# Updates with reversed orders and norms in three parts, attention's tail rearranged, and the counts shared anew

## What was changed

Four things. In the update, VectorE scales block k + 1 ahead of blending block k (before: block k + 2 behind it), TensorE multiplies block k ahead of transposing block k + 1, and ScalarE applies SiLU to block k ahead of copying the transposed block k + 1. The normalisation goes in three parts (blocks 0 to 4, 5 to 7, 8 and 9) instead of two halves, with four buffers instead of two. In attention's tail, the ends of all but the last three groups are read back from DRAM before the last stores, and those of the last three are copied from the output tiles in SBUF; the exponentials come ahead of the copies of those ends, and the denominators are joined and turned ahead of the sums. In attention's loop, ScalarE's two layers of another part's small network come ahead of the group's output copies. Last, the counts of the stages: 28 to 40 (qkv0), 144 to 140 (tab0), 22 to 14 (att0), 12 to 10 (upd0), 26 to 36 (qkv1), 122 unchanged (tab1), 22 to 16 (att1), 16 to 14 (upd1).

```diff
-COUNTS = {"qkv0": range(0, 28), "tab0": range(28, 172), "att0": range(172, 194), "upd0": range(194, 206),
-          "qkv1": range(206, 232), "tab1": range(232, 354), "att1": range(354, 376), "upd1": range(376, TILES)}
+COUNTS = {"qkv0": range(0, 40), "tab0": range(40, 180), "att0": range(180, 194), "upd0": range(194, 204),
+          "qkv1": range(204, 240), "tab1": range(240, 362), "att1": range(362, 378), "upd1": range(378, TILES)}
...
 # update
-    HALF = n // 2
+    PARTS = (range(0, 5), range(5, 8), range(8, n))
+    NORMS = {6: (0,), 7: (1, 2), 8: (3, 4), 9: (5, 6)}
...
 # update, TensorE
             for k in range(n):
                 kinds = tile_kinds(nc, K, k)
-                if k + 1 < n:
-                    flip_in(k + 1)
...
                 last.then_inc(mapped, 1)
+                if k + 1 < n:
+                    flip_in(k + 1)
...
 # update, ScalarE
             turn_out(0)
             for k in range(n):
+                act.wait_ge(mapped, k + 1)
+                if k >= 2:
+                    act.wait_ge(less, k - 1)
+                nc.scalar.activation(lift[k % 2][:, :, :].rearrange("p j d -> p (j d)"), acc[k % 2][:, :], ACT.Silu).then_inc(lit, 1)
                 if k + 1 < n:
                     turn_out(k + 1)
-                act.wait_ge(mapped, k + 1)
-                if k >= 2:
-                    act.wait_ge(less, k - 1)
-                nc.scalar.activation(lift[k % 2][:, :, :].rearrange("p j d -> p (j d)"), acc[k % 2][:, :], ACT.Silu).then_inc(lit, 1)
-                if k == HALF:
-                    root(0)
-                if k > HALF:
-                    normalise(k - HALF - 1)
-            root(1)
-            for k in range(HALF - 1, n):
+                for r in range(2):
+                    if k == PARTS[r].stop:
+                        root(r)
+                for i in NORMS.get(k, ()):
+                    normalise(i)
+            normalise(PARTS[1].stop - 1)
+            root(2)
+            for k in PARTS[2]:
                 normalise(k)
...
 # update, VectorE
             scale(0)
-            scale(1)
             for k in range(n):
-                if k == HALF + 1:
-                    finish(0)
+                if k + 1 < n:
+                    scale(k + 1)
+                for r in range(2):
+                    if k == PARTS[r].stop + 1:
+                        finish(r)
                 blend(k)
-                if k + 2 < n:
-                    scale(k + 2)
-                if k >= HALF + 2:
-                    grade(k - HALF - 2)
-            grade(HALF - 2)
-            finish(1)
-            for k in range(HALF - 1, n):
+                for i in NORMS.get(k - 1, ()):
+                    grade(i)
+            for k in NORMS[n - 1]:
+                grade(k)
+            finish(2)
+            for k in range(PARTS[1].stop - 1, n):
                 grade(k)
...
 # attention, SyncE behind the last group
             for k in range(RO):
-                sp.wait_ge(stored[k], 16 * len(range(k, G, RO)))
-            sp.wait_ge(shared, G)
+                sp.wait_ge(stored[k], 16 * len(range(k, G - RO, RO)))
+            sp.wait_ge(shared, G - RO)
             for i in range(l + 1):
                 for j in range(J):
-                    sp.dma_start(tails[i][:, j, :, :], ends_d[i][j]).then_inc(tails_in[i], 16)
+                    sp.dma_start(tails[i][0:G - RO, j, :, :], ends_d[i][j][0:G - RO]).then_inc(tails_in[i], 16)
+            for h in range(G - RO, G):
+                sp.wait_ge(copied, copies(h + 1))
+                for i in range(l + 1):
+                    for f, p in enumerate((0, P - 1)):
+                        sp.dma_start(tails[i][h:h + 1, :, f, :], out[h % RO][p:p + 1, :, i * V:i * V + P]).then_inc(tails_in[i], 16)
...
 # attention, TensorE behind the last group
-            pe.wait_ge(joined, 14)
             pe.wait_ge(copied, copies(G))
-            for i in range(2 + l):
+            for i in (1, 0, 2)[:2 + l]:
+                if i == 1:
+                    pe.wait_ge(joined, 11)
+                if i == 0:
+                    pe.wait_ge(joined, 14)
...
 # attention, ScalarE: the copies of the ends, moved behind the four exponentials
-            for i in range(l + 1):
-                for f in range(2):
-                    act.wait_ge(tipped, 2 * i + f + 1)
-                    nc.scalar.activation(edge_sum[i][:, f, :].rearrange("p (g j) -> p j g", j=J),
-                                         pq[f][:, 0:TILES].rearrange("p (j g) -> p j g", j=J), ACT.Copy).then_inc(gathered, 1)
...
 # attention, VectorE behind the last group
-            dve.wait_ge(gathered, 2)
-            join(nc.vector.tensor_tensor(mine, last_sum, share, ALU.mult))
             join(nc.vector.tensor_tensor(less_own, last_den, share, ALU.mult))
-            join(nc.vector.tensor_tensor_scan(run_sum[:, 1:TILES + 1], decay, mine, 0.0, ALU.mult, ALU.add))
             join(nc.vector.tensor_tensor_scan(run_den[:, 1:TILES + 1], decay, less_own, 0.0, ALU.mult, ALU.add))
             dve.wait_ge(lifted, 4)
-            for i, (here, run) in enumerate(((first_sum, run_sum), (first_den, run_den))):
-                nc.vector.tensor_tensor(here, here, own, ALU.mult).then_inc(opened, 1)
...
+            nc.vector.tensor_tensor(first_den, first_den, own, ALU.mult).then_inc(opened, 1)
+            nc.vector.tensor_tensor(less_own, run_den[:, 0:TILES], past, ALU.mult).then_inc(opened, 1)
+            dve.wait_ge(opened, 5)
+            join(nc.vector.tensor_tensor(first_den, first_den, less_own, ALU.add))
+            dve.wait_ge(gathered, 2)
+            join(nc.vector.tensor_tensor(mine, last_sum, share, ALU.mult))
+            join(nc.vector.tensor_tensor_scan(run_sum[:, 1:TILES + 1], decay, mine, 0.0, ALU.mult, ALU.add))
```

More of the change, by code:

```diff
@@ L696, in update @@
         sd, rs, nm = (s.sb(x, [P, SLOTS]) for x in ("sd", "rs", "nm"))
-        norm = [s.sb(f"norm{u}", [P, J, P]) for u in range(2)]
+        norm = [s.sb(f"norm{u}", [P, J, P]) for u in range(4)]
         flip = [s.ps(f"flip{u}") for u in range(2)]
@@ L706, in part, with own, part_of @@
             return slice(k * J, k * J + J)
-        def half(r):
-            return slice(r * HALF * J, (r + 1) * HALF * J)
+        def own(r):
+            return slice(PARTS[r].start * J, PARTS[r].stop * J)
+        def part_of(k):
+            return [r for r in range(3) if k in PARTS[r]][0]
         @block.sync
@@ L775, in normalise @@
             def normalise(k):
-                u = k % 2
-                act.wait_ge(over, 2 * (k // HALF) + 2)
-                if k >= 2:
-                    act.wait_ge(graded, k - 1)
+                u = k % 4
+                act.wait_ge(over, 2 * part_of(k) + 2)
+                if k >= 4:
+                    act.wait_ge(graded, k - 3)
                 for j in range(J):
@@ L786, in root @@
             def root(r):
-                act.wait_ge(summed, HALF * (r + 1))
-                nc.scalar.activation(sd[:, half(r)], mv[:, half(r), 1:2].rearrange("p j o -> p (j o)"), ACT.Sqrt,
+                act.wait_ge(summed, PARTS[r].stop)
+                nc.scalar.activation(sd[:, own(r)], mv[:, own(r), 1:2].rearrange("p j o -> p (j o)"), ACT.Sqrt,
                                      bias=K.eps[:, 0:1]).then_inc(rooted, 1)
@@ L791, in _ @@
             for k in range(n):
-                if k + 1 < n:
-                    turn_out(k + 1)
                 act.wait_ge(mapped, k + 1)
@@ L797, in _ @@
                 nc.scalar.activation(lift[k % 2][:, :, :].rearrange("p j d -> p (j d)"), acc[k % 2][:, :], ACT.Silu).then_inc(lit, 1)
-                if k == HALF:
-                    root(0)
-                if k > HALF:
-                    normalise(k - HALF - 1)
-            root(1)
-            for k in range(HALF - 1, n):
+                if k + 1 < n:
+                    turn_out(k + 1)
+                for r in range(2):
[6 more added lines that the diff above has]
+            for k in PARTS[2]:
                 normalise(k)
@@ L848, in finish @@
                 dve.wait_ge(rooted, r + 1)
-                nc.vector.reciprocal(rs[:, half(r)], sd[:, half(r)]).then_inc(over, 1)
+                nc.vector.reciprocal(rs[:, own(r)], sd[:, own(r)]).then_inc(over, 1)
                 dve.wait_ge(over, 2 * r + 1)
-                nc.vector.scalar_tensor_tensor(nm[:, half(r)], mv[:, half(r), 0:1].rearrange("p j o -> p (j o)"), -1.0, rs[:, half(r)],
+                nc.vector.scalar_tensor_tensor(nm[:, own(r)], mv[:, own(r), 0:1].rearrange("p j o -> p (j o)"), -1.0, rs[:, own(r)],
                                                ALU.mult, ALU.mult).then_inc(over, 1)
             def grade(k):
-                u = k % 2
+                u = k % 4
                 if k == 0:
@@ L864, in _ @@
             scale(0)
-            scale(1)
             for k in range(n):
-                if k == HALF + 1:
-                    finish(0)
-                blend(k)
-                if k + 2 < n:
```

(62 more changed lines are left out.)

## The program it belongs to

```python
def gt_layer(x, ntype, etype, src, dst, Wk, Wq, Wv, Wa, Watt, Wmsg, pri, skip, g, b):
    k = typed_linear(x, ntype, Wk).reshape(n, H, HS)      # q and v alike
    kT = jnp.einsum('nhd,htdo->nhto', k, Watt)
    vT = jnp.einsum('nhd,htdo->nhto', v, Wmsg)
    kw = kT[src, :, etype]
    m = vT[src, :, etype]
    a = jnp.einsum('ehd,ehd->eh', kw, q[dst]) * pri[:, etype].T / SQRT_D
    att = edge_softmax(a, dst, n)
    hag = jax.ops.segment_sum((m * att[:, :, None]).reshape(-1, H * HS), dst, num_segments=n)
    h = jax.nn.silu(typed_linear(hag, ntype, Wa))
    alpha = jax.nn.sigmoid(skip[ntype])[:, None]
    h = h * alpha + x * (1.0 - alpha)
    mu = jnp.mean(h, axis=-1, keepdims=True)
    var = jnp.mean((h - mu) ** 2, axis=-1, keepdims=True)
    return (h - mu) * jax.lax.rsqrt(var + 1e-05) * g + b
```

## Baseline

| stretch of the profiled execution, us | length | PE busy | DVE busy | ACT busy | POOL busy | granted clock |
|---|---|---|---|---|---|---|
| 137 to 203, qkv of layer 0 | 66 | 55.86 | 46.35 | 25.62 | 28.26 | 0.87 |
| 203 to 500, tab of layer 0 | 297 | 237.31 | 129.61 | 118.05 | 231.59 | 0.60 |
| 500 to 1026, att of layer 0, its groups | 526 | 418.36 | 375.40 | 360.87 | 396.72 | 0.91 |
| 1026 to 1057, att of layer 0, its tail | 31 | 4.22 | 11.32 | 6.21 | 13.85 | 0.54 |
| 1057 to 1163, upd of layer 0 | 106 | 30.15 | 56.33 | 34.28 | 60.63 | 0.52 |
| 1163 to 1235, qkv of layer 1 | 72 | 58.74 | 51.58 | 24.84 | 41.29 | 0.78 |
| 2060 to 2091, att of layer 1, its tail | 31 | 6.13 | 13.72 | 6.83 | 13.77 | 0.54 |
| 2091 to 2200, upd of layer 1 and what follows | 109 | 28.22 | 56.41 | 33.50 | 65.72 | 0.55 |

### Profiler output for the unedited kernel

How to read it: one execution, slowest core, us unless ns; L and a number is a source line. 1 busy time by engine, 2 the same in 40 slices (tenths; PEclk the granted TensorE clock), 3 DMA queues, 4 the chain that set the end, 5 groups by cost and what they waited for, 6 DMA issues and landing times. The chain is left out here.

```text
span 3219.7 us, 51259 instructions
## 1 busy us (share of the span) xinstructions
PE 2404.6 (75%) x14692; PEld 1858.3 (58%) x14692; DVE 1988.7 (62%) x4492; ACT 1495.9 (46%) x3057; POOL 2005.4 (62%) x1899
## 2 busy tenths in 40 slices
PE   1678885888886266987588888533868999996887
PEld 1455664776664244665577777433655666554675
DVE  6764445777775365444577777445436888886444
ACT  0133444777775152443355555324444555554444
POOL 5457886777777755887677777673007777775000
PEclk9975667999997575556799999756888999997898
DMA  9959996777765346999699898556626666662753
GB/s 297 239 220 397 387 393 191 204 205 205 205 198 124 91 105 248 399 370 372 192 283 280 278 279 278 151 118 175 209 95 180 192 192 192 192 187 84 248 193 117
DMA packets 510362, 721.74 MB, mean 224 GB/s; under 512 B 123729, under 2 KB 393752, under 8 KB 484228
## 3 DMA queue, kind: packets, MB, share of 16 engines
q1 hardware_dynamic: 223876, 427.67, 38.5%
q0 software_dynamic: 107568, 158.76, 20.1%
q10 hardware_dynamic: 178656, 132.04, 12.8%
HBM read 334.65 MB, written 383.69 MB: 223 GB/s over the span
## 5 line engine op out<-in xcount | busy, mean ns | idle before, releaser
L1714 POOL DMA_INDIRECT att_rows<-table,kvrow x784 | 743.6, 948 | 263.9 <-issue 231.3
L2374 POOL DMA_INDIRECT msg_rows<-rows,msg_src x392 | 394.5, 1006 | 258.6 <-DMA msg_src<-in_src_pt 139.5
L1457 POOL DMA_INDIRECT matrix<-count,place x294 | 461.5, 1570 | 89.4 <-issue 89.4
L1735 PE MATMUL att_pq<-wide,att_near 128*128 x1568 | 335.2, 297 | 160.6 <-DVE att_prod L1957 93.1
L1523 DVE COPY tab_part<-tab_bank 128x512 f32<-128x512 f32 x400 | 257.5, 686 | 316.9 <-DMA table<-tab_part 274.7
L1570 PE MATMUL tab_bank<-wk,tab_kv 32*128 32x256 f32 x1600 | 336.4, 642 | 41.7 <-DVE tab_part L1523 40.2
L1735 PEld LDWEIGHTS att_pq<-wide,att_near 128*128 128x128 f32 x1568 | 252.1, 202 | 185.2 <-issue 183.5
L1542 ACT ACTIVATE tab_part<-tab_bank 128x512 f32<-128x512 f32 x400 | 217.1, 594 | 287.7 <-DMA table<-tab_part 251.1
L1737 PE MATMUL att_pq<-wide,att_far 128*128 x1568 | 317.4, 286 | 0.0
L1570 PE MATMUL tab_bank<-wv,tab_kv 32*128 32x256 f32 x1600 | 308.3, 577 | 0.0
L1570 PEld LDWEIGHTS tab_bank<-wk,tab_kv 32*128 32x128 f32 x1600 | 190.3, 282 | 139.9 <-DVE tab_part L1523 101.0
(11 more groups left out here) (464 smaller groups left out, 5516.0 us busy)
## 6 DMA issues: line engine op xcount, KB each, us to landing
table<-tab_part SPq DMA_DIRECT2D x200, 1024.0 KB
att_sums<-att_out ACTq DMA_DIRECT2D x98, 528.0 KB
gcn_cells<-matrix SPq DMA_DIRECT2D x50, 808.0 KB
att_sums<-att_out ACTq DMA_DIRECT2D x98, 272.0 KB
att_message<-in_ea_rows SPq DMA_DIRECT2D x98, 256.0 KB
msg_hidden<-hidden SPq DMA_DIRECT2D x196, 128.0 KB
sums<-msg_out ACTq DMA_DIRECT2D x98, 256.0 KB, 8.8
nb_cells<-matrix SPq DMA_DIRECT2D x25, 808.0 KB
```

What stands on the lines that cost most here:

```text
L1457: nc.gpsimd.indirect_dma_start(D.matrix, place, K.count[:, col:col + 1], None, compute_op=ALU.add).then_inc(added[b % BLOCKS], 16)
L1714: nc.gpsimd.indirect_dma_start(rows[g % RR][:, j, :], None, D.table, bass.IndirectOffsetOnAxis(ap=K.kvrow[:, t:t + 1], axis=0)).then_inc(r ...
L1735: nc.tensor.matmul(pq[g % 2][:, j * P:(j + 1) * P], near[g % RE][:, j, :], queries[:, bass.ds(window[j], 1), :].rearrange("p t d -> p (t d ...
L2374: nc.gpsimd.indirect_dma_start(rows[g % RR][:, j, :], None, D.rows, bass.IndirectOffsetOnAxis(ap=src[:, t:t + 1], axis=0)).then_inc(rows_i ...
```

## On the chip

Run time went down by 1.7%.

| | median, us | runs | range |
|---|---|---|---|
| kernel before | 3219.0 | 4 | 3216.57 to 3222.59 |
| changed kernel | 3166.26 | 4 | 3161.87 to 3166.7 |

The changed kernel takes 0.9832 of the time of the kernel before (95% interval 0.9815 to 0.9849), 53 us less. Its profiled execution has a span of 3165.0 us, against 3219.7.

What follows compares the result with a forecast made beforehand. The prediction took chains between engines, no engine being full, to bound the update and attention's tail, with gathers pacing the new update loop. Sum: 3219 - 52 (updates) - 16 (tails) + 2 (counts) = 3153 us, 3138 to 3172 in 8 of 10 cases.

Steps and rivals of the forecast that it cites:

- The loop of the update: Update stages of both layers: a turn falls from 7.92 us to about 5.2, the stage from 104 to 77, 26 us off each.
- the four steps between two blends: Update loop: scaling a block, transposing and copying it, multiplying the block before and SiLU; VectorE idles 3.54 us per 7.92 us turn.
- the pace of the gathers: Update loop: four GpSimd gathers a block, 4 x (0.99 + 0.30) = 5.2 us, set the turn, above VectorE's own 4.4 us.
- The same gain in layer 1: Update of layer 1: 26 us saved as in layer 0, 52 us in all.
- GpSimd would be done in time: Update stage: GpSimd's counts, which ended 28.08 us before the stage did, now with ten end just ahead of it.
- Attention's tail: End of attention: early exponentials, denominators' join off the path, last DRAM trip made an SBUF copy; some 8 us per layer, 16 in all.
- the copy from SBUF: Attention's tail: the last trip through DRAM becomes a copy in SBUF, part of some 8 us saved in each layer.
- The counts: Counts moved to the qkv stages: ten more in layer 1 cost 19 us against GpSimd's 22.8 us wait; loss of 1 to 3.
- The other side: Qkv and update stages: counts landing late beside denser traffic become the last wait, gathers land slower; all given back, 3228 us; slower 0.01.

## Review

### Why the prediction was right in its direction and its range, and 13 us too good

The kernel was forecast at 3153 us and took 3166, 53 us less than before instead of 66. The cause is the update's new orders, in which one block's steps run beside another's: they gave 24.5 us in layer 0 and 8.5 in layer 1, and with them alone in the old kernel the two updates fell by 24.2 and 7.1 us. That the total came so near is in part luck. Attention of layer 0 gave 5.5 us by something that the forecast's sum didn't have, and code that didn't change was 6.5 us shorter in the profiled execution; without these two the time would have been about 3178 us, outside the range of 3138 to 3172. The saving is 1.7%, clear of the noise. If only 2% or more is called faster, it is the same, to which the forecast had given 0.03 and not 0.96, though its own range reached down to a saving of 1.5%.

**The loop of the update: right.** It was forecast that the four steps between two blends would run beside another block's blend, that a turn would fall from 7.92 us to the pace of the gathers (5.2), and that a stage would lose 26 us. Update 0 fell from 104.6 to 80.1 us, by 24.5, of which 20.5 lie in the nine turns between its first and its last blend. Its path is the one forecast: the gathers ended 51.6 us into the stage (52 forecast), the last block was taken up 4.3 us later (3), and the rest took 24.2 (22). That a turn took 5.28 us on average, so near to 5.2, is chance in layer 0: VectorE waited 0.70 us for gathers in the loop, its turns took 4.3 to 4.9 us where they carried no normalised blocks and up to 8.5 where they did. In layer 1 the gathers did set the pace of the middle turns, 5.2 to 5.3 us each, with VectorE waiting 0.8 to 0.9 us for them in each. The stage of layer 0 ends with VectorE, as forecast, and GpSimd had nothing left 8.5 us ahead of the end. With the update's part alone in the old kernel it took 80.4, so the update's part needs no help from attention or the counts. The norms in three parts have no share in it: with two halves again, and the orders and four norm buffers kept, the stage took 79.0 us. Those reversed orders are the main cause of the outcome, 33.0 of the 47.4 us that the changed stages gave. The engines' orders were not tried one by one, nor the buffers by themselves.

**The same gain in layer 1: wrong.** 26 us were taken off each update, and this failed for the second. VectorE was done there after 80.7 us, as in layer 0, but the stage lasted 101.2 against 109.7: 8.5 us saved. The step that failed is that the end of VectorE's chain is the end of the stage. What ends it is a wait for stores, or in some runs for the counts themselves, which the last column of counts holds up. Left without counts, that update took 86.6 us; with 14 other columns 85.8; with only the very last column exchanged for another (and all ends of tiles read through DRAM, which alone left 101.5 us), 85.5. The hold-up came along to each stage that got the column: 10.3 us in the table stage, 10.1 and 12.8 us in attention 1. The kernel before had it too, but its VectorE ran to 100.5 us, so most of it lay hidden: the stage ended 9.2 us behind VectorE there, 20.6 in the changed kernel and 4.7 in the one without counts in that stage. The shorter loop brought it to light. The forecast took the counts' cost from GpSimd's issue, 1.88 us each, and that GpSimd would be done in time told nothing of when the adds had landed.

What is special about that column can be read in the kernel: the 50000 edges are filled up to 50176, and its 128 edges are all filling, so they name the same pair. One of them carries the count and the other 127 are sent to cells of 2 bytes that lie side by side. That the adds are slow because they meet in the same few bytes is argued, not shown: a column with 127 spread cells wasn't tried, and no run rules out another property of that column.

**Attention's tail: the sum nearly right by luck, its parts not.** 16 us were forecast, 8 in each layer. Layer 0 gave 12.0 and layer 1 1.8, and the latter is within what that stage differs by from run to run: its old code took 554.1 and 551.4 us. In layer 0 some 5.5 us come from a part of the change that the forecast passed over, ScalarE's small network ahead of the output copies: with the old order there attention 0 took 544.8 us instead of 539.3. Layer 1 has no network and nothing to gain by it. That leaves 6.5 of the 8 us for the tail itself. And the copy from SBUF, taken for a gain over the trip through DRAM, is none: with all ends read through DRAM, attention took 536.7 and 549.3 us, 2.6 and 3.0 less. The copy turns 8 transfers of layer 1 into 20 on one queue, whose issue lasted 16.0 us and ended 10.4 us after the last store's issue, where the 8 are issued in 3.6 us. The step that failed counted a transfer's trip and not its issue. Issuing half of the copies from ScalarE brought attention 1 to 550.2 us only, so the queue is a part of it and what else holds that tail stays open.

**The counts: right in size.** A loss of 2 us was allowed for the fuller qkv stages; qkv 1 kept its length (72.8, then 72.6 us), with GpSimd's wait at its end down from 22.8 to 4.1 us. Alone, the new shares gave a ratio of 0.9986; with everything but them, attention 0 took 2.4 us more. So they cost nothing and gave about 2 us.

**The other side** (counts landing late as the last wait) was named as what would give everything back. It happened in one of the four qkv and update stages, for another reason than the dense traffic that was given.

Put together, the stages gave 24.5 + 8.5 + 12.0 + 1.8 and 0.6 elsewhere, 47.4 us. The 5 us up to the 53 measured lie in code that didn't change, whose larger part took between 947 and 960 us in the profiled executions of these kernels.

### What to carry to other kernels

Where a software pipeline of several engines idles on all of them, look for the one order in which an engine issues the next block's early step ahead of this block's late one: here it took a turn from 7.9 to 5.3 us, and a further split of the norms added nothing to it. Bound the gain by the next limit, here four gathers a block and VectorE's own work. Then ask of the stage's end not which engine stops last but which transfer lands last; a stage that is shortened on its engines may only uncover it. Filling that repeats one index is worth a look of its own wherever it is scattered or added: here it was 1 column of 392 and cost 10 to 16 us where it lay ahead of a wait. And count the issues of small transfers in a tail as work of the queue that issues them.

### What the runs showed of the hardware

- An accumulating scatter of one column of filling (128 adds of 2 bytes, 127 of them to adjacent cells) was followed by 17 us in which all queues of the core together moved 1 to 25 GB/s; single packets of 512 and 1056 bytes took up to 14 and 16 us, against 0.03 and 0.05. Ordinary columns of 128 adds beside the same stores showed none of it. The Trainium skill ("DMA: Bandwidth & Descriptors", Specifications) says that pieces under 512 bytes make the DMA engine read, modify and write. That would hold for every column alike, so it doesn't explain this one by itself. The same page of the Trainium skill (Queues, rings and completion order) says that a transfer's signal lands only after every earlier write of that DMA engine, across its queues. The traces fit this, without showing the write that was waited for: with the norms in two halves the packets of update 1's last stores had all run 82.3 us into the stage, but SyncE waited 18.8 us for their signal and the stage lasted 101.1.
- SyncE issued 8 strided transfers of 0.5 KB rows in 3.58 us (0.45 each) when the queues were quiet, but took 7.28 us for 8 (0.91 each) and 8.69 us for 12 tiny ones (0.72 each) while the last groups' stores ran.
- Ten more accumulating scatters, 1.88 us of GpSimd each, in a stage whose GpSimd had 22.8 us left cost nothing in time (qkv 1: 72.8, then 72.6 us), and neither did 12 plain ones of 1.26 us in qkv 0 (67.6, then 67.5 us).
